# Sparse attention on eight cores: softmax's window part, pieces of the projections and two products in other places of the schedule

**Profiler page.** The page is one execution under the profiler, slowest core; times in us unless marked ns, Lnnn a source line. Parts: engine busy times, 40 slices in busy tenths (PEclk is TensorE's granted clock), DMA queues, the critical chain, the costliest instruction groups (busy, mean ns, idle before and its releaser), DMA issues. The chain is left out here.

```text
span 1111.3 us, 20511 instructions; the slowest of 8 cores (1103.7 to 1111.3 us)
## 1 busy us (share of the span) xinstructions
PE 957.3 (86%) x6780; PEld 820.8 (74%) x6780; DVE 836.1 (75%) x1612; ACT 776.3 (70%) x2154; POOL 577.9 (52%) x734
## 2 busy tenths in 40 slices
PE   5478898989998999887998889898989899888698
PEld 4267798878887888776888778788878888745443
DVE  4445878887888788876988588879877888986554
ACT  3347776978697869777887669787868786753343
POOL 2240555756574757574665366574756575671000
PEclk9668988998899899989998689889988998988799
DMA  3133132303130314004310423041304121000000
GB/s 89 26 79 74 32 71 55 87 19 73 34 91 15 91 35 97 10 8 95 75 35 1 96 61 77 6 100 32 77 5 109 39 70 42 10 20 1 5 6 9
DMA packets 39481, 54.38 MB, mean 49 GB/s; under 512 B 11280, under 2 KB 29136, under 8 KB 39248
## 3 DMA queue, kind: packets, MB, share of 16 engines
q1 hardware_dynamic: 39216, 52.78, 20.1%
q10 hardware_dynamic: 160, 0.30, 0.1%
HBM read 5.85 MB, written 1.05 MB: 6 GB/s over the span
## 5 line engine op out<-in xcount | busy, mean ns | idle before, releaser
L1201 PE MATMUL bank<-kv_part,pick 128*128 128x256 f32 x1536 | 273.4, 317 | 21.7 <-DVE k_selected L1360 20.9
L1201 PEld LDWEIGHTS bank<-kv_part,pick 128*128 128x128 f32 x1536 | 224.2, 205 | 36.5 <-issue 26.9
L1180 PEld LDWEIGHTS bank<-v_block_mean,prob_t 128*128 128x128 f32 x1536 | 203.4, 205 | 21.8 <-issue 20.6
L1180 PE MATMUL bank<-v_block_mean,prob_t 128*128 128x34 f32 x1536 | 206.5, 282 | 14.6 <-ACT prob_t L972 11.9
L437 POOL TENSOR_TENSOR v_prod<-v_sel,exps 128x512 f32<-128x512 f32 x128 | 135.1, 1055 | 85.4 <-DVE o_tok L1441 82.1
L864 ACT ACTIVATE v_sel<-bank 128x256 f32<-128x256 f32 x256 | 111.4, 435 | 77.9 <-PE bank L1201 76.2
L1341 DVE TENSOR_REDUCE c_scores<-bank 128x2 f32<-128x512 f32 (+1 forms) x192 | 131.9, 687 | 40.3 <-PE bank L1142 35.7
L1360 DVE TENSOR_TENSOR k_selected<-bank,tok_queries 128x256 f32<-128x256 f32 x256 | 105.4, 419 | 73.4 <-ACT v_sel L864 72.9
L1441 DVE TENSOR_REDUCE o_tok<-v_prod 128x128 f32<-128x896 f32 (+1 forms) x120 | 139.3, 1178 | 8.1 <-POOL v_prod L435 7.4
L957 ACT ACTIVATE below_max<-bank,c_scores 128x256 f32<-128x256 f32 x256 | 110.7, 501 | 46.5 <-DVE c_scores L1341 45.3
L797 POOL TENSOR_TENSOR v_prod<-tok_queries,tok_keys 128x256 f32<-128x256 f32 (+1 forms) x64 | 100.8, 1588 | 68.2 <-DVE exps L1400 42.7
(11 more groups left out here) (267 smaller groups left out, 1917.3 us busy)
## 6 DMA issues: line engine op xcount, KB each, us to landing
q_stack<-q_parts SPq DMA_DIRECT2D x256, 128.0 KB, 2.3
k_stack<-k_part SPq DMA_DIRECT2D x256, 32.0 KB, 1.9
prev_keys<-tok_keys SPq DMA_DIRECT2D x32, 63.5 KB
prev_values<-tok_values_gates SPq DMA_DIRECT2D x32, 63.5 KB
w_in<-attn_w SPq DMA_DIRECT2D x4, 396.0 KB, 3.6
q_parts<-moe_w SPq DMA_DIRECT2D x1, 1024.0 KB, 5.3
conv_w_raw<-conv_w SPq DMA_DIRECT2D x2, 288.0 KB, 4.4
tokens_dram<-tokens SPq DMA_DIRECT2D x2, 256.0 KB, 2.0
```

The costliest lines, as they stand in the source:

```text
L1180: last = mm(PV[:, i * VW:(i + 1) * VW], prob_t[k % 2][:, tile_cols(f * len(tiles) + i)], vc[g][:, f, head, :], start=f == 0, stop=f == nk - 1)
L1201: last = mm(GA[n % 2][:, t * 2 * GD:(t + 1) * 2 * GD], pick[k % 2][:, tile_cols(f * len(tiles) + j - tiles[0])], cols, start=f == 0 and a ...
```

**Starting point.**

| what | value |
|---|---|
| time, median of 3 | 1113.33 us (1112.79 to 1121.16) |
| the profiled execution | 1113.02 us, its span 1111.3 us |
| TensorE matmuls busy | 957.3 us (86%) |
| VectorE busy | 836.1 us (75%) |
| ScalarE busy | 776.3 us (70%) |
| GpSimd busy | 577.9 us (52%) |
| mean granted TensorE clock, this core | 0.905 |

**Reference program.**

```python
def nsa(x, Wq, Wk, Wv, Wg, Wo):              # H = 8 heads, DH = 32, blocks of C = 4 tokens, window W = 2
    ...
    kc = kb.mean(3); vc = vb.mean(3)         # keys and values averaged over each block
    sc = jnp.einsum('bhsd,bhnd->bhsn', q, kc) * scale
    pc = msoftmax(sc, cmask[None, None])
    oc = jnp.einsum('bhsn,bhnd->bhsd', pc, vc)                 # compressed part
    sel_scores = jnp.where(not_own[None, None], pc, -1.0)
    top_idx = jax.lax.top_k(sel_scores, NSEL - 1)[1]           # one block besides the own one
    ...
    of = jnp.einsum('bhsk,bhskd->bhsd', pf, sv)                # own block and picked block
    ...
    ow = jnp.einsum('bhsj,bhsjd->bhsd', pw, vw)                # window: this token and the one before
    g = jax.nn.sigmoid(x @ Wg).reshape(b, s, 3, H).transpose(0, 3, 1, 2)
    o = g[..., 0:1] * oc + g[..., 1:2] * of + g[..., 2:3] * ow
    return o.transpose(0, 2, 1, 3).reshape(b, s, H * DH) @ Wo
```

**Modification.** The window part of softmax's inputs (the copies of diagonals, the own block's mean, the gate's inputs) becomes a function of its own. For the first group of heads it runs in step 5 of its own period, for the second in step 0 of the next; softmax's inputs then run in step 2 of every period, which was step 3 in odd periods. Keys, queries and some token projections move to other steps, the output product of the first group from steps 0 and 1 to 2 and 4, local sums and weighted sums by a step or so, and one of the two places where the rows of the norm are scaled is split over two steps. On TensorE the first-hit product is issued ahead of the compressed one, and now waits for the exponential too; on ScalarE the 0/1 matrix is made ahead of the exponential, and the pick ahead of the copy of the compressed product.

```diff
         START, TAIL = -1, GIS
-        STEPS = {"o0": 0, "o1": 0, "y": 1, "n0": 10, "n1": 10, "r": 11}
+        STEPS = {"o0": 2, "o1": 2, "y": 4, "n0": 10, "n1": 10, "r": 11}
         STEPS_BEFORE_H = {"o0": -1, "o1": -1, "y": 0, "F0": 3, "F1": 3, "U0": 4, "U1": 4, "Y": 5}
-        STEPS_SAME_H = {"k": 2, "q0": 3, "q1": 4, "t0": 5, "t1": 6, "t2": 6, "t3": 7, "t4": 7, "t5": 8, "t6": 9, "t7": 10}
-        STEPS_NEXT_H = {"h0": 4, "h1": 4, "k": 5, "q0": 6, "q1": 6, "t0": 7, "t1": 7, "t2": 8, "t3": 8, "t4": 9, "t5": 9, "t6": 10, "t7": 10}
+        STEPS_SAME_H = {"k": 0, "q0": 0, "q1": 1, "t0": 5, "t1": 6, "t2": 6, "t3": 7, "t4": 8, "t5": 8, "t6": 9, "t7": 10}
+        STEPS_NEXT_H = {"h0": 4, "h1": 4, "k": 6, "q0": 6, "q1": 7, "t0": 7, "t1": 8, "t2": 8, "t3": 9, "t4": 9, "t5": 10, "t6": 10, "t7": 11}
         STEPS_AFTER_FFN = {"h0": 8, "h1": 8, "k": 9, "q0": 9, "q1": 10, "t0": 10, "t1": 10, "t2": 11, "t3": 11, "t4": 11, "t5": 12, "t6": 12, "t7": 12}
...
-        LOCAL_SUMS = [{1: [0], 2: [1], 3: [2], 4: [3, 4]}, {1: [0], 2: [1], 3: [2], 4: [3], 5: [4]}]
-        SUMS = [{5: [0], 6: [1], 7: [2, 3], 8: [4], 9: [5, 6], 10: [7]}, {6: [0], 7: [1], 8: [2], 9: [3], 10: [4, 5], 11: [6, 7]}]
-        SOFTMAX_AT = [2, 3]
+        LOCAL_SUMS = [{1: [0], 2: [1], 3: [2], 4: [3, 4]}, {2: [0], 3: [1], 4: [2, 3], 5: [4]}]
+        SUMS = [{6: [0], 7: [1, 2], 8: [3, 4], 9: [5], 10: [6, 7]}, {6: [0], 7: [1], 8: [2], 9: [3], 10: [4, 5], 11: [6, 7]}]
+        SOFTMAX_AT = 2
+        WINDOWS_AT = 5
...
         def weigh_tile(eng, gi, g, j):
...
                             pool.wait_ge(m["local_ready"], gi * (BLK + 1) + i - 1)
-                        if i == BLK - 1 and g:
-                            pool.wait_ge(m["ex_in"], gi)
                         if i < BLK:
...
-                def normed_rows(n, ready):
+                def normed_rows(n, ready, tiles):
...
                     act.wait_ge(m["gained"], n)
-                    for j in range(TILES):
+                    for j in tiles:
                         last = nc.scalar.activation(h[:, j, :], ln.xg[:, j, :], ACT.Identity, scale=ln.rstd[:, j:j + 1])
-                    last.then_inc(m[ready], 1)
+                    if tiles[-1] == TILES - 1:
+                        last.then_inc(m[ready], 1)
...
                 def norm_ends(gi, k):
...
                     if k == NORMED_H_AT and has_ffn(out):
-                        normed_rows(norms_until(it) - (it < ITS), "f_normed")
-                    if k == (FFN_NORMED_H_AT if has_ffn(out) else NORMED_H_AT) and it < ITS:
-                        normed_rows(norms_until(it), "h_ready")
+                        normed_rows(norms_until(it) - (it < ITS), "f_normed", range(TILES))
+                    if it < ITS:
+                        if has_ffn(out):
+                            if k == FFN_NORMED_H_AT:
+                                normed_rows(norms_until(it), "h_ready", range(TILES))
+                        elif k in (NORMED_H_AT, NORMED_H_AT + 1):
+                            normed_rows(norms_until(it), "h_ready", range(BLK) if k == NORMED_H_AT else range(BLK, TILES))
...
                 def keep_selected(gi, g, k, part):
...
                 def hot_keys(gi, g, k):
...
+                    act.wait_ge(m["turned"], gi * UNITS + k + 1)
                     if k >= 2:
...
                     if two:
+                        pick_first(*two)
                         keep_compressed(*two)
-                        pick_first(*two)
                     if three:
                         keep_selected(*three, 1)
-                    if k == SOFTMAX_AT[gi % GROUPS] + 1 and gi:
+                    if k == SOFTMAX_AT + 1 and gi:
                         softmax_exps(gi - 1, (gi - 1) % GROUPS)
...
                     if one:
+                        hot_keys(*one)
                         probabilities(*one)
-                        hot_keys(*one)
...
                 def expert_rows():
...
                     w, ps = len(tiles) * P, unit_bank(k)
+                    pe.wait_ge(m["prob_ready"], u0 + k + 1)
                     pe.wait_ge(m["hot_ready"], u0 + k + 1)
...
                     if two:
+                        first_hit(*two)
                         compressed(*two)
-                        first_hit(*two)
                     if three:
...
                 NORM_AT, NORMED_AT = [7, 8, 8], 9
-                SM_FIRST, SM_SECOND, SM_STEPS = 3, 6, 7
-
-                def softmax_inputs(gi, g):
+                SM_WINDOWS, SM_FIRST, SM_SECOND, SM_STEPS = 3, 5, 8, 9
+
+                def window_inputs(gi, g):
...
                     f, w, c = f_sc[g], w_sc[g], c_sc[g]
-                    ef, ew, ec = exf[g], exw[g], exc[g]
-                    dve.wait_ge(m["k_sel_ready"], gi * UNITS + UNITS + 2)
                     dve.wait_ge(m["local_ready"], gi * (BLK + 1) + BLK + 1)
-                    dve.wait_ge(m["cmp_copied"], gi * UNITS + UNITS + 1)
-                    v.memset(f[0:1, 0:BLK, :, BLK:], NEG)
                     v.memset(w[0:1, 0, 0, :], NEG)
-                    flat = lambda t: t.rearrange("p j h -> p (j h)")
-                    v.memset(c[0:1, 0, 0:BLK, :], NEG)
                     v.tensor_copy(by_r(w[:, 1]), diagonal(f, 0, 0, BLK))
...
                     chain(v.tensor_scalar(own, own, 1.0 / BLK, None, ALU.mult))
+                    flat = lambda t: t.rearrange("p j h -> p (j h)")
+                    chain(tt(mx[:, 2, :], flat(w[:, 0]), flat(w[:, 1]), ALU.max))
+                    tt(exw[g], w[:].rearrange("p a j h -> p a (j h)"), mx[:, 2, :].unsqueeze(1).to_broadcast([P, 2, NW]), ALU.subtract)
+                    v.tensor_scalar(g_in[:], tok_vg[gi % 3][:, :, GD:], -80.0, None, ALU.max).then_inc(m["gate_in_ready"], 1)
+                    chain.finish(SM_WINDOWS)
+
+                def softmax_inputs(gi, g):
+
+                    chain = Chain(dve, m["c_step"], gi * SM_STEPS, SM_WINDOWS)
+                    f, c = f_sc[g], c_sc[g]
+                    dve.wait_ge(m["k_sel_ready"], gi * UNITS + UNITS + 2)
+                    dve.wait_ge(m["cmp_copied"], gi * UNITS + UNITS + 1)
+                    v.memset(f[0:1, 0:BLK, :, BLK:], NEG)
+                    chain(v.memset(c[0:1, 0, 0:BLK, :], NEG))
+                    rows = lambda t: t[:].rearrange("p j h c -> p (j h) c")
+                    flat = lambda t: t.rearrange("p j h -> p (j h)")
                     v.scalar_tensor_tensor(out=mx[:, 0, :], in0=flat(c[:, 0]), scalar=FLOOR, in1=flat(c[:, 1]), op0=ALU.max, op1=ALU.max)
-                    v.tensor_reduce(mx[:, 1, :], f[:].rearrange("p j h c -> p (j h) c"), X_AXIS, ALU.max)
-                    chain(tt(mx[:, 2, :], flat(w[:, 0]), flat(w[:, 1]), ALU.max))
-                    v.tensor_scalar(g_in[:], tok_vg[gi % 3][:, :, GD:], -80.0, None, ALU.max).then_inc(m["gate_in_ready"], 1)
-                    two = lambda k: mx[:, k, :].unsqueeze(1).to_broadcast([P, 2, NW])
-                    tt(ef[:].rearrange("p j h c -> p (j h) c"), f[:].rearrange("p j h c -> p (j h) c"), spread(mx[:, 1, :], 2 * BLK), ALU.subtract)
-                    tt(ew, w[:].rearrange("p a j h -> p a (j h)"), two(2), ALU.subtract)
-                    tt(ec, c[:].rearrange("p a j h -> p a (j h)"), two(0), ALU.subtract).then_inc(m["ex_in"], 1)
+                    chain(v.tensor_reduce(mx[:, 1, :], rows(f), X_AXIS, ALU.max))
+                    tt(exf[g].rearrange("p j h c -> p (j h) c"), rows(f), spread(mx[:, 1, :], 2 * BLK), ALU.subtract)
+                    tt(exc[g], c[:].rearrange("p a j h -> p a (j h)"), mx[:, 0, :].unsqueeze(1).to_broadcast([P, 2, NW]),
+                       ALU.subtract).then_inc(m["ex_in"], 1)
                     chain.finish(SM_FIRST)
...
                 def softmax_sums(gi, g):
...
                             centre(st.x[image_of(p.gi)][:], [1])
-                    softmax_at = SOFTMAX_AT[gi % GROUPS]
                     if k == 1 - gi % GROUPS:
                         low_keys(gi, gi % GROUPS)
-                    if gi and k == softmax_at + 2:
+                    if gi and k == SOFTMAX_AT + 2:
                         softmax_weights(before)
...
                         selected_scores(*three)
-                    if gi and k == softmax_at:
+                    if gi and k == SOFTMAX_AT:
                         softmax_inputs(before, g_before)
-                    if gi and k == softmax_at + 1:
+                    if gi and k == SOFTMAX_AT + 1:
                         softmax_sums(before, g_before)
+                    if k == WINDOWS_AT and gi % GROUPS == 0:
+                        window_inputs(gi, gi % GROUPS)
+                    if k == 0 and gi and gi % GROUPS == 0:
+                        window_inputs(before, g_before)
+                    if k == UNITS:
+                        window_inputs(gi, gi % GROUPS)
                     sums = SUMS[gi % GROUPS]
...
```

**Predicted.** TensorE was taken to bound the attention, its matmuls busy 86% of the span. The terms 17 - 5 + 15 + 6 = 33 us, of which 25 us was taken, gave 1088 us, range 1066 to 1110 us.

**Outcome.** Slower: a run takes 2.4% more time than it did.

The kernel became slower: 1141.09 us (median of 4, 1134.82 to 1144.11) against 1113.07 us, a ratio of 1.0237 with a 95% interval of 1.0207 to 1.0267. The profiled execution after took 1144.11 us, its span 1141.9 us; the slowest core before had 1111.3 us.

The account below looks back on a forecast made before the run.

Parts of the forecast that it names:

- keys and queries in less crowded steps: Keys and queries moved to less crowded steps should save 6 us of TensorE's normed-stack waits and those behind them.
- The wait for the exponential: TensorE's first-hit product now also waits for the exponential; its 11.9 us of waits were let grow by 5 us.
- 17 us back on the picks: First-hit product ahead of the compressed product: each pick about 1 us earlier, 17 us of TensorE's score-bank waits back.
- The net forecast of 12 us: Reordering the two TensorE products: 17 us back on pick waits, less 5 us more waiting for the exponential.
- strongest case for a slower kernel: Exponential late about 0.5 us in 100 units, new bursts stalling TensorE: 1128 us; chance 0.10 for slower by over 1%.
- The term for softmax's window part: Window part leaves VectorE's burst before TensorE's gap: 2.5 us of burst, 1 us of slow clock, six places, about 15 us.
- the waits for the normed stack shrink: TensorE's normed-stack waits, 15.6 us before, were to shrink; 6 us saved on them and those behind them.

**Why the prediction was wrong.**

The forecast was 1088 us, faster; the kernel took 1141.1 us.

**Main cause of the measured outcome: the keys and queries of the even periods in steps 0, 0 and 1.** Moved alone in the kernel before they made it 1138.6 us, 25.6 us slower; put back alone in the changed kernel they gave 18.8 us of the 28 us back, and put back together with the output product (and one token projection) they gave all of it back (1112.9 us). The move alone in the kernel before is not quite the move in the changed kernel, because there the keys enter steps that still hold the output product. Two things work here, and no run separates their shares; on the slowest core 18.7 of the 30.6 us more are idle time of TensorE and 11.9 us are busy time. First, ScalarE's copy of the keys must wait until the transfers that read the old ones have landed: 59.4 us of ScalarE in 8 waits after, and TensorE's wait for the bank behind it, 26.8 us in 7 waits from 100 to 960 us, was not there before. Second, TensorE's clock. With the keys moved alone the transfers held ScalarE only 3 times, and still the seven even periods took 26 us more together, and the matmuls of the whole kernel were busy 975.8 us, not 957.3. In the one period looked at it was 3.9 us more, 3.5 us of it busy time: more matmuls in a step that ran mostly at the lower clock (granted 0.52 before, 0.65 then), and a slow stretch in another step (1.00 before, 0.65 then) behind a gap that had grown from 1.94 to 2.84 us.

**The step that failed: that keys and queries in less crowded steps save 6 us.** It asked how full a step is on the computing engines, and not when the tile that is written over comes free. The rows for it were at hand: the page of before lists 256 transfers each into the stacks, and its timeline has the last of them issued 1.8 us after an even period's first mask product. The change also put the queries of the odd periods a step later, so that the last issue fell 8.6 us after that point (285.10 us), just where the keys had been moved to. Nor did the move bring the saving it was to bring: the waits for the normed stack stayed at 15.5 us with the keys moved alone, and at 3.1 us, as in the changed kernel, with the keys put back alone.

**The wait for the exponential was mis-sized: forecast to grow by 5 us, it grew by 31.6 us** (9.4 to 41.0 us, with only the order of the two products and of ScalarE's steps changed in the kernel before). The other half of this step held: the forecast gave 17 us back on the picks, the run gave 17.7 us. The net forecast of 12 us became 0.8 us lost with the order alone, 9.4 us lost on top of softmax's split and the odd periods' tables, and 17 us lost in the whole change (1141.1 us, and 1123.8 with the order put back alone). By the code, the compressed product had been work that TensorE could do while ScalarE finished the 0/1 matrix; with the first-hit product ahead and the exponential last, it waits for both. The forecast's strongest case for a slower kernel had named this wait, at 0.5 us in 100 units; together with new bursts its 1128 us was still 13 us short.

**The term for softmax's window part, 15 us, rested on two misread rows and a slip.** It put 2.5 us of VectorE's burst and 1 us of slow clock at six places, which makes 21 us and not 15. It took TensorE's gap of 3.40 us for selected products as typical; there are seven such gaps on that core before the change, one in each even period after the first, and five of them were 1.94 or 1.95 us, with the clock at 1.00 in that step in four of the five. And it took 1.62 us as the price of the copy. Of its 16 instances the median is 0.158 us; seven take 1.62 to 1.66 us. The timeline before, GpSimd and VectorE:

```profile
521.69 2.42 POOL L797 TENSOR_TENSOR v_prod<-tok_queries,tok_keys 128x1024 f32<-128x1024 f32 x1 [0.35 <-DVE f_scores L1330]
522.54 1.62 DVE L1388 COPY w_scores<-f_scores 128x32 f32<-128x32 f32 x1
```

and after:

```profile
410.31 2.40 POOL L796 TENSOR_TENSOR v_prod<-tok_queries,tok_keys 128x1024 f32<-128x1024 f32 x1 [1.16 <-DVE f_scores L1336]
411.25 1.51 DVE L1409 SCALAR_TENSOR_TENSOR maxima<-c_scores 128x32 f32<-128x32 f32 x1
```

The copy ended at 524.16 us, where GpSimd's product ended at 524.11; after the change the copy is elsewhere, and the next small instruction of the burst ends at 412.76 us, with GpSimd's at 412.71. The hold moved to its neighbour. It is so throughout: all seven long copies before end 48 to 53 ns after a GpSimd product, and the nine short ones have none beside them; of the neighbour's 16 instances after, 15 take 0.74 to 1.54 us, each ending 46 to 52 ns after a GpSimd product, and the one without takes 0.193 us. The groups before:

```profile
L1388 DVE COPY w_scores<-f_scores 128x32 f32<-128x32 f32 x16 | 12.9, 807 | 0.0
L1393 DVE SCALAR_TENSOR_TENSOR maxima<-c_scores 128x32 f32<-128x32 f32 x16 | 3.1, 192 | 0.5
```

and after:

```profile
L1409 DVE SCALAR_TENSOR_TENSOR maxima<-c_scores 128x32 f32<-128x32 f32 x16 | 19.1, 1194 | 0.5
L1388 DVE COPY w_scores<-f_scores 128x32 f32<-128x32 f32 x16 | 4.7, 296 | 0.0
```

The copy lost 8.2 us and the other gained 16.0 us; VectorE's busy time rose by 36.8 us with the same number of instructions. That GpSimd is what holds them is read from these ends; no run takes the GpSimd product away. The Trainium skill, in "SBUF — State Buffer", section "Who interferes with whom", says that the two engines share a pair of ports under an exclusive lock, and that a VectorE instruction with two inputs in SBUF contends for it with a GpSimd instruction that reads SBUF. The neighbour is such an instruction, and its rows agree, to within 0.05 us at the end. Softmax's split, the odd tables and the places of the sums were together worth 9.5 us, where the forecast gave 21 us to this term and the one for keys and queries.

**Not in the sum at all: the output product in steps 2 and 4.** With the keys back in place it cost 9.3 us (1122.3 against 1112.9 us; one token projection moved with it). In the kernel with the keys alone put back, output and key pieces share a step, in which TensorE waited 2.58 us for the exponential and the clock was 0.68. In the changed kernel the keys are elsewhere, so how much of the 9.3 us it costs there is open.

**What was right:** that the waits for picks give 17 us back, and that the waits for the normed stack shrink. These fell from 15.6 to 3.1 us, and the odd periods of the slowest core from 413.1 to 407.1 us, though not by the move of the even periods' keys. Which of the other moves did it, the odd periods' tables or the split rows of the norm, is not separated.

**What to carry to other kernels.**

Before a piece of work is moved earlier, list what has to be free for it, also the buffers that transfers still read: the issue time of the last transfer is in the timeline, and no busy share shows it. Compare busy time and granted clock too, not waits alone: moving the keys alone added 6.6 us of idle time and 18.5 us of busy time to the same matmuls. When two products are swapped because one releases something sooner, count what the other had been hiding; here 18 us of waits became 32 us of others. A small instruction with an odd duration is to be compared with its median, and with what the neighbouring engine does at its end, before its time is counted as its own.

**What the hardware showed that was not expected.**

One period of one execution, all cores on the same program, took 54.7 us on core 0 and 61.2 us on core 6. The windows of the fifth period after, core 0:

```profile
277.00:331.70 54.70, 47.75 (x366) 43.61 (x365) 49.69 (x93) 42.34 (x126) 34.65 (x45) 0.97 0.30 69
```

and core 6:

```profile
276.50:337.70 61.20, 53.91 (x368) 49.77 (x367) 48.90 (x93) 42.51 (x127) 34.69 (x44) 0.86 0.28 64
```

The wait of TensorE for the keys was 3.01 us on core 0 and 3.98 us on core 6, and both then waited 2.2 us for the selected products. On core 0 the clock was 1.00 through that step and the next; on core 6 it was 0.71 and then 0.50. Of the 6.5 us between the two cores 6.2 us are busy time of the same work, at a mean granted clock of 0.86 and not 0.97. The length of the wait does not decide it: in the fifteenth period core 0 waited 3.38 us for the keys, saw 0.70 and 0.50 and took 60.6 us, while core 6 waited 3.78 us, stayed at 1.00 in both steps and took 55.6 us, and both waited 2.15 us for the selected products. What does decide it stays open.

Such stretches fell on different cores in different periods, and the slowest core is what is timed. Core 6 had three of them (in the fifth, seventh and eleventh period), and its seven even periods took 12 us more than the median core's; that is most of the 17 us between its span and the median span (1141.9 and 1124.6 us), in an execution whose spans differ by 19.4 us, not 7.6. The Trainium skill, in "TensorE: Matmul & The Clock Gate", part 1, says that the clock gate follows how busy the engine has been. That all these falls stand behind waits agrees with it; these rows do not tell which wait is followed by a fall.
